# Second normalisation by tiles inside the expert phase, its last shared slice behind the routed tiles

**Trace summary.** One profiled execution on the slowest core, in us unless ns is written; L12 is line 12 of the kernel. 1 busy time (PEld: TensorE's weight loads), 2 busy tenths in 40 slices (PEclk: granted clock), 3 DMA queues, 4 the chain that ended last, 5 costly groups with the idle time before them and its releaser, 6 DMA issues. The chain is left out here.

```text
span 1547.6 us, 25173 instructions
## 1 busy us (share of the span) xinstructions
PE 1425.4 (92%) x8344; PEld 1070.8 (69%) x8344; DVE 1145.4 (74%) x1567; ACT 611.9 (40%) x1078; POOL 739.4 (48%) x661
## 2 busy tenths in 40 slices
PE   4799999999999999999999979999479989989998
PEld 3578877887788788778877858777356645445557
DVE  5797898888988978988889856455677655666652
ACT  4344443433433444334434312454233214445551
POOL 3166667666766666676666452221656100222240
PEclk8899999999999999999999989999779979999999
DMA  5233232233323422333332226696735644555232
GB/s 186 83 123 104 89 116 90 96 122 115 102 86 104 128 96 89 114 93 97 116 116 75 80 89 212 213 407 228 223 130 204 167 125 133 148 149 145 78 89 82
DMA packets 89412, 202.79 MB, mean 131 GB/s; under 512 B 13704, under 2 KB 15368, under 8 KB 88952
## 3 DMA queue, kind: packets, MB, share of 16 engines
q1 hardware_dynamic: 85576, 189.50, 38.1%
q0 software_dynamic: 3760, 12.32, 2.6%
HBM read 169.29 MB, written 36.19 MB: 133 GB/s over the span
## 5 line engine op out<-in xcount | busy, mean ns | idle before, releaser
L929 DVE SCALAR_TENSOR_TENSOR ss_cv<-ss_pp,ss_cpar,ss_cv 128x511 f32<-128x511 f32 (+2 forms) x288 | 214.4, 746 | 26.9 <-ACT ss_cv L779 19.5
L949 DVE TENSOR_TENSOR_SCAN ss_Lm<-ss_daz,ss_id 128x1024 f32<-128x1024 f32 x64 | 198.4, 3100 | 0.4
L72 PE MATMUL ss_pp<-xT,wx 128*128 128x512 f32 x384 | 159.2, 415 | 13.7 <-PEq L61 8.9
L73 PE MATMUL ss_pp<-xT,wx 128*128 128x512 f32 x384 | 150.9, 393 | 0.0
L74 PE MATMUL ss_pp<-xT,wx 128*128 128x512 f32 x384 | 150.6, 392 | 0.0
L2304 ACT ACTIVATE fi_PT<-fi_p 128x512 f32<-128x512 f32 x160 | 89.9, 595 | 113.8 <-PE fi_p L2122 113.8
L1097 POOL TENSOR_TENSOR ss_CD<-ss_din,ss_Cc 128x1024 f32<-128x1024 f32 x48 | 119.9, 2498 | 20.5 <-ACT ss_Cc L799 20.5
L1124 POOL TENSOR_TENSOR ss_rstd<-ss_var,ss_half 128x1 f32<-128x1 f32 x64 | 67.4, 1053 | 116.7 <-DVE ss_var L1008 116.2
L1111 POOL TENSOR_TENSOR ss_z<-ss_zf,ss_z 128x512 fp32r<-128x512 f32 x64 | 102.4, 1600 | 28.8 <-ACT ss_z L845 28.7
L72 PE MATMUL ss_pt<-ss_wo,ss_z 128*128 128x512 f32 x256 | 108.0, 422 | 2.3 <-POOL ss_z L1111 2.3
L779 ACT ACTIVATE ss_cv<-ss_pp,ss_cpar 128x512 f32<-128x512 f32 x96 | 74.0, 771 | 86.2 <-PE ss_pp L74 86.2
(11 more groups left out here) (369 smaller groups left out, 3572.7 us busy)
## 6 DMA issues: line engine op xcount, KB each, us to landing
ss_daz<-daz_dram SPq DMA_DIRECT2D x64, 512.0 KB, 3.8
ss_stage<-w_pieces SPq DMA_DIRECT2D x102, 256.0 KB
ss_din<-din_dram SPq DMA_DIRECT2D x48, 512.0 KB, 5.3
mo_raw_gu<-w_gu SPq DMA_DIRECT2D x34, 512.0 KB, 5.5
mo_raw_dn<-w_dn SPq DMA_DIRECT2D x35, 256.0 KB, 6.9
y_dram<-x SPq DMA_DIRECT2D x31, 256.0 KB, 6.0
QK<-q_stack SPq DMA_DIRECT2D x32, 192.0 KB, 4.5
QK<-k_stack SPq DMA_DIRECT2D x32, 192.0 KB, 5.7
```

The costliest lines, as they stand in the source:

```text
L72: pe.matmul(out, lhs[0], rhs[0], start=start, stop=False)
L73: pe.matmul(out, lhs[0], rhs[1], start=False, stop=False)
L929: dve.scalar_tensor_tensor(cv[:, m % 2, i:], pp[:, m % 2, :L - i], cpar[:, m, KC - 1 - i:KC - i], cv[:, m % 2, i:], ALU.mult, ALU.add).the ...
L949: dve.tensor_tensor_scan(Lm[:, j % 2, :], daz[:, j % 2, :], id8[:].rearrange("p h t -> p (h t)"), 0.0, ALU.mult, ALU.add).then_inc(scan, 1)
```

**Timings so far.**

| what | value |
|---|---|
| median of three runs | 1551.77 us |
| profiled execution, its own time | 1549.42 us |
| profiled execution, span of the trace | 1547.6 us |
| TensorE busy, whole span | 1425.4 us (92%) |
| TensorE busy and granted clock, 1000 to 1064 us (routed tiles) | 63.32 of 64 us, 1.00 |
| TensorE busy and granted clock, 1064 to 1110 us | 34.47 of 46 us, 0.94 |
| TensorE busy and granted clock, 1110 to 1140 us | 9.39 of 30 us, 0.50 |
| VectorE busy, 1110 to 1140 us | 24.01 of 30 us |
| ScalarE, one Silu of a 128x512 tile (n1, at 1113.43 us) | 0.63 us |
| ScalarE, one normalising pass (n1, at 1129.25 us) | 0.81 us |
| VectorE, statistics of one tile (n1): the two small operations after the first | 0.18 and 0.15 us |

**Reference program.**

```python
s   = state_space_block(layernorm(x))                 # s_acc
moe = sum_over_2_chosen_of_16_experts(xn) + shared_expert(xn)
x1  = x + s * silu(moe)                               # residual of layer 1
xn  = (x1 - mean(x1)) / sqrt(var(x1) + 1e-5)          # second normalisation
q, k, v = xn @ wq.T, xn @ wk.T, xn @ wv.T             # then attention, a ranked mixture, the output
```

**Patch.** The n1 phase is gone. Its work is done tile by tile in the expert phase: as soon as the second addition of token tile i is done, ScalarE takes its Silu, VectorE multiplies by s, adds x and takes the statistics, GpSimd takes the root, ScalarE normalises, TensorE transposes, and ScalarE and VectorE write the two parts of `xT`. The addition of x, which GpSimd did, and all eight low parts are now VectorE's. The first weighted addition reads the sum from PSUM, so the ScalarE copy is gone, and the sums use six banks. The last two units of the shared expert run behind the routed tiles. The query weights are loaded in four pieces through two slots and split ahead of the first addition, all low parts on VectorE. GpSimd issues the gathers of tile i (for i of 2 and more) behind the root of tile i - 2.

```diff
-        yg = [sgl[:, 0], sgl[:, 1], af[:, 0], af[:, 1]] + [rdn[i][:, j].bitcast(F32) for i in range(2) for j in range(2)]
+        later = raw_gu[:].rearrange("p s (h n) -> p (s h) n", n=DM)
+        yg = [later[:, i, :] for i in range(8)]
+        xr, prod = later[:, 8:16, :], later[:, 16:18, :]
+        gate, xn = xgT, [sgl[:, 0], sgl[:, 1], af[:, 0], af[:, 1]]
...
+        sum_bank = [pd[:, 0, :], pd[:, 1, :], pg[:, 0, :], pg[:, 1, :], pu[:, 0, :], pu[:, 1, :]]
+        NSB = len(sum_bank)
...
         units = [(e, b) for e in range(EB) for b in range(NB)]
-        FIRST = len(units)
+        FIRST = len(units) - NB
         pairs = [(i, j) for i in range(TT) for j in range(2)]
         def loads(n):
...
+            for k in range(KD):
+                if k >= 2:
+                    sp.wait_ge(wql, k - 1)
+                sp.dma_start(raw_dn[:, k % 2, :], w_q[:, k * DM:(k + 1) * DM]).then_inc(ld_wq[k % 2], 16)
+                for i in (2 * k, 2 * k + 1):
+                    sp.dma_start(xr[:, i, :], x_dram[i * P:(i + 1) * P, :]).then_inc(ldx[i], 16)
+            for i in range(TT):
+                sp.wait_ge(x_d, i + 1)
+                sp.dma_start(x1_dram[i * P:(i + 1) * P, :], f_acc[:, i, :]).then_inc(x_kept, 16)
+            sp.wait_ge(x_kept, 16 * TT)
...
+            def turn_x1(i):
+                pe.wait_ge(xn_d, i + 1)
+                if i >= 2:
+                    pe.wait_ge(lo_d, i - 1)
+                for k in range(KD):
+                    last = pe.transpose(px[:, i % 2, k * P:(k + 1) * P], xn[i % 4][:, k * P:(k + 1) * P], ident[:])
+                last.then_inc(tr_d, 1)
             for i in range(TT):
-                pe.wait_ge(f_d, max(i - 1, 0))
+                if i >= NSB:
+                    pe.wait_ge(f_d, i - NSB + 1)
                 for e in range(EB):
-                    last = matmul3(pe, pd[:, i % 2, :], both(a, slice(None), e, slice(i * P, (i + 1) * P)),
+                    last = matmul3(pe, sum_bank[i % NSB], both(a, slice(None), e, slice(i * P, (i + 1) * P)),
                                    both(dn, slice(None), e), e == 0, e == EB - 1)
                 last.then_inc(dp, 1)
+            for i in range(TT):
+                turn_x1(i)
...
             for u in range(FIRST, len(units)):
                 shared(u)
-            for i in range(TT):
-                act.wait_ge(dp, i + 1)
-                if i >= NX:
-                    act.wait_ge(y_st[i - NX], 16 * len(range(i - NX, NT, NY)))
-                act.activation(f_acc[:, i, :], pd[:, i % 2, :], ACT.Copy).then_inc(f_d, 1)
+            def weigh_x1(i):
+                act.wait_ge(f_add, i + 1)
+                if i >= 2:
+                    act.wait_ge(prod_d, i - 1)
+                act.activation(gate[:, i % 2, :], f_acc[:, i, :], ACT.Silu).then_inc(gate_d, 1)
+            def normalise(i):
+                act.wait_ge(shift_d, i + 1)
+                if i >= 4:
+                    act.wait_ge(tr_d, i - 3)
+                act.activation(xn[i % 4], f_acc[:, i, :], ACT.Identity, scale=rstd[:, i:i + 1], bias=shift[:, i:i + 1]).then_inc(xn_d, 1)
+            def high_x1(i):
+                act.wait_ge(tr_d, i + 1)
+                act.activation(xT[0][:, :, i * P:(i + 1) * P], px[:, i % 2, :].rearrange("p (k t) -> p k t", k=KD), ACT.Copy).then_inc(hi_d, 1)
+            for k in range(KD):
+                act.wait_ge(ld_wq[k % 2], 16 * (k // 2 + 1))
+                act.activation(wq[0][:, k, :], raw_dn[:, k % 2, :], ACT.Copy).then_inc(wqh, 1)
+            for i in range(TT + 3):
+                if i < TT:
+                    weigh_x1(i)
+                if 2 <= i < TT + 2:
+                    normalise(i - 2)
+                if i >= 3:
+                    high_x1(i - 3)
...
                                         bass.IndirectOffsetOnAxis(ap=slot_u[:, t:t + 1], axis=0)).then_inc(got[t % NX], 16)
...
+            def root(i):
+                pool.wait_ge(ve_d, i + 1)
+                pool.tensor_tensor(rstd[:, i:i + 1], ve[:, i:i + 1], minus_half[:, i:i + 1], ALU.pow).then_inc(rstd_d, 1)
+            pool.wait_ge(half_d, 1)
             for n, (i, j) in enumerate(pairs):
+                if j == 0 and i >= 2:
+                    root(i - 2)
                 if n >= NG:
-                    pool.wait_ge(f_add, n - NG + 1)
+                    pool.wait_ge(f_add, (n - NG) // 2 + 1)
                 pool.indirect_dma_start(yg[n % NG], None, y_dram,
                                         bass.IndirectOffsetOnAxis(ap=at_u[:, j * TT + i:j * TT + i + 1], axis=0)).then_inc(back[n % NG], 16)
+            root(TT - 2)
+            root(TT - 1)
...
             for u in range(FIRST, len(units)):
                 shared(u)
-            for n, (i, j) in enumerate(pairs):
-                if j == 0:
-                    dve.wait_ge(f_d, i + 1)
-                else:
-                    dve.wait_ge(f_add, n)
-                dve.wait_ge(back[n % NG], 16 * (n // NG + 1))
-                dve.scalar_tensor_tensor(f_acc[:, i, :], yg[n % NG], route_wt[:, i, j:j + 1], f_acc[:, i, :],
-                                         ALU.mult, ALU.add).then_inc(f_add, 1)
+            def add(i):
+                for j in range(2):
+                    n = 2 * i + j
+                    if j:
+                        dve.wait_ge(f_d, i + 1)
+                    else:
+                        dve.wait_ge(dp, i + 1)
+                    dve.wait_ge(back[n % NG], 16 * (n // NG + 1))
+                    dve.scalar_tensor_tensor(f_acc[:, i, :], yg[n % NG], route_wt[:, i, j:j + 1], f_acc[:, i, :] if j else sum_bank[i % NSB],
+                                             ALU.mult, ALU.add).then_inc(f_add if j else f_d, 1)
+            def mix(i):
+                dve.wait_ge(gate_d, i + 1)
+                dve.tensor_tensor(prod[:, i % 2, :], s_acc[:, i, :], gate[:, i % 2, :], ALU.mult).then_inc(prod_d, 1)
+                dve.wait_ge(prod_d, i + 1)
+                dve.wait_ge(ldx[i], 16)
+                dve.tensor_tensor(f_acc[:, i, :], xr[:, i, :], prod[:, i % 2, :], ALU.add).then_inc(x_d, 1)
+                dve.wait_ge(x_d, i + 1)
+                dve.bn_stats(stats[:, i, :], f_acc[:, i, :]).then_inc(stat_d, 1)
+                dve.wait_ge(stat_d, i + 1)
+                dve.bn_aggr(mv[:, i, :], stats[:, i, :]).then_inc(mv_d, 1)
+                dve.wait_ge(mv_d, i + 1)
+                dve.tensor_scalar(ve[:, i:i + 1], mv[:, i, 1:2], EPS, None, ALU.add).then_inc(ve_d, 1)
+            def shifted(i):
+                dve.wait_ge(rstd_d, i + 1)
+                dve.scalar_tensor_tensor(shift[:, i:i + 1], mv[:, i, 0:1], -1.0, rstd[:, i:i + 1], ALU.mult, ALU.mult).then_inc(shift_d, 1)
+            def low_x1(i):
+                dve.wait_ge(hi_d, i + 1)
+                part = (slice(None), slice(None), slice(i * P, (i + 1) * P))
+                dve.tensor_tensor(xT[1][part], px[:, i % 2, :].rearrange("p (k t) -> p k t", k=KD), xT[0][part].bitcast(F32),
+                                  ALU.subtract).then_inc(lo_d, 1)
+            dve.memset(minus_half[:], -0.5).then_inc(half_d, 1)
+            for k in range(KD):
+                dve.wait_ge(wqh, k + 1)
+                dve.tensor_tensor(wq[1][:, k, :], raw_dn[:, k % 2, :], wq[0][:, k, :].bitcast(F32), ALU.subtract).then_inc(wql, 1)
+            for i in range(TT + 3):
+                if i < TT:
+                    add(i)
+                if 2 <= i < TT + 2:
+                    shifted(i - 2)
+                if i < TT:
+                    mix(i)
+                if i >= 3:
+                    low_x1(i - 3)
...
-        moe_phase(nc, w_gu, w_dn, route_par, xn_dram, y_dram, route_dram, xT, ident, x1)
+        wq_at = nc.sbuf_base + 4 * (TT * HN * 2 * HD + 4 * DM) + 2 * 5 * P
+        wq = [nc.alloc_sbuf_tensor_at(f"wq{i}", [P, KD, DM], F32R, offset=wq_at + 4 * KD * DM * i) for i in range(2)]
+        moe_phase(nc, w_gu, w_dn, route_par, xn_dram, y_dram, route_dram, xT, ident, x1, s_acc, x, x1_dram, w_q, wq)
         with nc.sbuf_tensor("V1", [P, TT, HN, 2 * HD], F32) as V1, ExitStack() as layer2:
...
-            with nc.sbuf_tensor("wq0", [P, KD, DM], F32R) as wq0, nc.sbuf_tensor("wq1", [P, KD, DM], F32R) as wq1:
-                layernorm_phase(nc, x, xT, ident, x1, "n1", s_acc, (w_q, wq0, wq1), x1_dram=x1_dram)
-                qkv_phase(nc, (wq0, wq1), w_k, w_v, rot, cos, sin, w_r, xT, ident, V1, q_stack, k_stack, g_dram, QK, w_ab, wa, mask, identb, maskb)
...
+            with nc.sbuf_tensor("wq", [P, 2, KD, DM], F32R):
+                qkv_phase(nc, wq, w_k, w_v, rot, cos, sin, w_r, xT, ident, V1, q_stack, k_stack, g_dram, QK, w_ab, wa, mask, identb, maskb)
...
```

More of the change, by code:

```diff
@@ L1158, in _, with moe_phase @@
             steps(pool, step)
-def moe_phase(nc, w_gu, w_dn, route_par, xn_dram, y_dram, route_dram, xT, ident, f_acc):
+def moe_phase(nc, w_gu, w_dn, route_par, xn_dram, y_dram, route_dram, xT, ident, f_acc, s_acc, x_dram, x1_dram, w_q, wq):
     with ExitStack() as ctx:
```

(23 more changed lines are left out.)

**Predicted.** A chain of handoffs, with VectorE becoming the limit: first addition near 1087, then 41 + 1 + 5 us to xT near 1134, query projection near 1135 against 1138.48; 3.5 us saved, 1548.3 us, range 1543.5 to 1553.

**After the run.** Run time stayed within half a per cent, up by 0.24%.

Over 20 runs each, the changed kernel took 1553.68 us (1550.87 to 1560.66) and the kernel before 1550.36 us (1546.76 to 1555.53): ratio 1.0024, 95% interval 1.0012 to 1.0035. It is slower by a quarter of a per cent, where 0.22% faster was forecast (1548.3 us against the 1551.77 us known then). The profiled execution took 1555.17 us, its span 1553.1 us.

The account below looks back on a forecast made before the run.

Parts of the forecast that it names:

- The step that failed: Before the first addition: last two query-weight pieces wait for a slot, a load and a split; addition near 1087, not 1084.
- The moved units fill the wait for the last store and the first gather: Behind the routed tiles: two shared units of 5.44 us each fill waits of 2.8 us (store) and 3.45 us (gather to addition).
- Tiles sooner by 10 us: Routed tiles: with two shared units moved behind them, they end some 10 us sooner.
- A new wait ahead of the sums: Before the sums: product, high part and low part of the last unit cost about 2.5 us; sums start near 1081.
- VectorE as the limit with 5.4 us a tile: Per token tile: two additions, four passes, small operations and waiting for Silu make VectorE the limit, about 5.4 us.
- The query phase starting at the low clock: Start of the query phase: still at the low clock, since TensorE has only transposes before; no size given.
- From the first addition to xT, 41 us for the tiles, 1 us for gathers and a tail of 5: Tiles to last statistics 41 us, gathers held behind roots 1, tail (root, normalise, transpose, split) 5; xT near 1134.
- The barrier: Between xT and query projection: one barrier dropped; xT ready near 1134, projection starts near 1135.
- a forecast 3.5 us sooner: Start of the query projection: near 1135 against 1138.48, 3.5 us saved.
- The rival of the prediction: VectorE's two-input passes at 1.02 us, every root holding gathers: 1553.5 us; no own chance, slower by over 0.3% had 0.10.

**Why the prediction was wrong.**

**The main cause.** Counted from the start of the shared expert, the change makes the routed tiles end 9.9 us sooner and shortens the way from the first weighted addition to a finished xT from 53.4 to 48.6 us. It loses this between the two: 22.2 us pass from the last tile to the first addition, where it was 6.3. Of the 22.2 us, 12.4 go to the two moved shared units and the wait behind them, up to the start of the sums. The other 9.9 us (6.0 before, spent on a gather) go to the query weights. VectorE must split the four pieces of the query weights before the first addition. The pieces go through two slots, and the third load waited 9.7 us for the first split, which stands behind the moved shared units. With a place for each piece, and nothing else changed, the first addition came 3.1 to 4.9 us sooner and the ratio to the kernel before went from 1.0019 (1.0007 to 1.0030) to 0.9984 (0.9971 to 0.9996). So the slots turned a small gain into the loss.

**The step that failed.** The prediction had this wait, but sized it too small. It let the sums start near 1081 us and put the first addition 6 us behind that, near 1087 us on the clock of the first trace of before, which is 166.2 us after the start of the shared expert. The sums started about as forecast (at 159.6 and 158.9 us in two traces, forecast 160.2), but the first addition came 9.9 and 8.7 us behind them, at 169.4 and 167.6. The step gave the two late pieces together a slot, a load and a split, and no row stood behind the time of the load. Measured, the third piece was used about 3.5 us after its issue (1081.96 to 1085.52, first trace) and the fourth about 5.2 us (1084.79 to 1090.01). The fourth was issued 2.8 us behind the third, because two loads of x stand between them in the queue. In the second trace they took 3.8 and 5.6 us, but the fourth was issued only 1.3 us behind the third; 8.2 us passed there from the issue of the third to the first addition, against 9.3. The Trainium skill, page "DMA: Bandwidth & Descriptors", section "Anatomy of one DMA — SWDGE (gpsimd) path", fits DMAs issued by GpSimd with about 2 us of fixed cost plus the bytes over 436 GB/s; for 256 KB that would be 2.6 us, as an estimate. The pieces here went through the queue of SyncE, which that fit does not cover, and took 3.5 and 5.2 us.

**The moved units fill the wait for the last store and the first gather:** wrong, though it set no time here. GpSimd's first gather waited for the constant of the roots, which VectorE set only behind the moved units, so it was issued at 160.5 us from the start of the shared expert (160.0 before). With that constant set at the start of the phase, and nothing else changed, it was issued at 149.7 us, but the first addition stayed at 168.8 us.

**Tiles sooner by 10 us:** right (9.9 and 10.6). **A new wait ahead of the sums:** right, 2.2 us on TensorE against 2.5. **VectorE as the limit with 5.4 us a tile:** right, 5.28. **The query phase starting at the low clock:** right, a granted clock of 0.50 over its first 3 us.

**From the first addition to xT, 41 us for the tiles, 1 us for gathers and a tail of 5:** 47 us forecast, 48.6 measured. The tiles with their gathers took 42.4 us, about as forecast. The second addition of a tile waited 1.23 and 1.00 us for its gather, both behind a root, and the tail took 6.2 us (from 1133.70, the end of the last variance, to 1139.86), because the last shift stands behind a low part on VectorE. **The barrier**, from the last operation on xT to the first query matmul: 1.35 us instead of 0.90, not foreseen; the cause was not tested.

The sum of these, about 1.4 to 3.2 us at the first addition, 1.5 in the chain and 0.45 at the barrier, takes the first query matmul from a forecast 3.5 us sooner to 0.2 us sooner or 1.7 later. It accounts for what happened up to there.

**The rival of the prediction**, VectorE's two-input passes at 1.02 us: did not occur; they ran at 0.69 us. In the kernel before, the same pass took 1.02 us where GpSimd's addition of x ran beside it and 0.69 and 0.68 us where it did not (at 1112.70 and 1123.33 us), and GpSimd no longer does that addition. The total came near its 1553.5 us for another reason. Nor do its terms give that figure: 16 passes by 0.33 us and 3 us of waits on top of 1548.3 us come to 1556.6 us.

**What stays open.** The median rose by 3.3 us, but the two traces of the changed kernel reach the first query matmul only 0.65 us later on average than those of before. The query stage (from the first query matmul to the first score matmul) was 98.5 and 98.6 us in the traces of before, and 98.5 to 101.1 us in six traces of the changed kernel and its variants. The shared expert's start, ahead of all that was changed, also differs by up to 3 us between traces. From the start of the shared expert to the first score matmul, the two traces of the changed kernel are thus 1.9 us longer on average than those of before.

What differs inside the query stage is mostly TensorE's clock. In three of those six traces (the first one of the changed kernel, the one with the constant set early, the one with the shared units ahead again) the granted clock was 0.57 to 0.63 from 76 to 80 us into the stage; in the other three and in both traces of before it was 1.00 there. In the layout explained in the last section, the first trace of the changed kernel:

```profile
1217.21:1221.21 4.00, 4.00 (x12) 3.11 (x12) 3.60 (x16) 1.71 (x3) 2.52 (x2) 0.57 1.04 224
```

and the first trace of before:

```profile
1214.48:1218.48 4.00, 4.00 (x19) 3.31 (x18) 3.65 (x20) 1.14 (x3) 1.89 (x2) 1.00 1.06 205
```

The value projection, in which this falls, took 27.9 us from its first matmul to its last instead of 26.3; that is 1.6 of the 2.6 us by which the query stage of the first trace of the changed kernel is longer. The other microsecond is lost at the start of the stage, where the low clock lasted longer (a granted clock of 0.69 from 3 to 6 us into it, against 0.97). Whether the change makes such falls more frequent, or this is scatter, the runs do not settle.

**What to carry to other kernels.**

When independent work is put into the wait of a chain, look at what stands last in the program order of the engine that the chain runs through. Here four small splits ahead of the first addition, fed through two slots, cost 3.1 to 4.9 us; without that wait the first query matmul came 2.4 us sooner than in the kernel before, with it 0.2 us sooner or 1.7 us later. A ring of two slots costs a full load time per reuse once its consumer cannot run ahead. Giving each piece a buffer that was free at that moment helped clearly, while issuing the gathers 10 us sooner did not move the first query matmul. A forecast of such a load should take the landing time of a busy queue from the trace, and count the loads that stand between.

**What was not expected of the hardware.**

The gap of 2.2 us ahead of the sums was followed by matmuls at the lower clock: in the changed kernel's first trace the granted clock was 0.68 over the 5 us from 1081.4 to 1086.4, and 1.00 right after. The same gap of 2.22 us stands in five traces; in four of them the clock fell to its lower level behind it, in the fifth (only the constant set early) it stayed at 1.00. The busy times by window say so (us; busy time and count of PE, PEld, DVE, ACT and POOL; granted clock, DMA share, GB/s):

```profile
1081.40:1086.40 5.00, 4.98 (x15) 4.01 (x16) 1.34 (x3) 0.87 (x2) 3.19 (x4) 0.68 0.63 173
1086.40:1105.00 18.60, 18.56 (x82) 15.02 (x80) 11.11 (x20) 3.22 (x5) 6.30 (x7) 1.00 0.54 169
```

At the lower clock, matmuls follow each other by 0.43 us instead of 0.23, as TensorE's timeline shows:

```profile
1081.42 0.77 PE L72 MATMUL mo_pd<-mo_dn,mo_a 128*128 128x512 f32 x1 [2.22 <-issue]
1081.98 0.63 PE L73 MATMUL mo_pd<-mo_dn,mo_a 128*128 128x512 f32 x1
1082.41 0.63 PE L74 MATMUL mo_pd<-mo_dn,mo_a 128*128 128x512 f32 x1
```

The eight sums took 23.5 us so, against 22.0 before. With only the constant that GpSimd's roots need set at the start of the phase they took 22.0 us behind the same gap, so the fall is not certain. The Trainium skill, page "TensorE: Matmul & The Clock Gate", section "What's actually happening", says that the clock follows how busy TensorE has been; the four traces with a fall agree in kind, with the lower clock behind a gap of 2.2 us. Where the weights no longer hold the first addition, this slower first sum does: with a place for each weight piece it took 4.6 us from its first matmul to the addition (1081.63 to 1086.24).
